# Two-layer graph attention on eight cores: the last four loads halved, masks made load by load, the last half epilogue spread out

## The diff under test

The last four loads, not the last two, go as two transfers of 256 KB each (one for each step), with their rows laid out for it in memory. In row passes after the first, VectorE makes both masks of both steps of a load when it comes to the load's first step; for the halved loads it makes the two masks of one step at a time. Before, at each step t it made the minus mask of step t + 1 first and then the plus mask of step t. Both masks of step 11 of the last row pass now head the list of last masks; before, its minus mask was made in the loop. The pieces of the epilogue behind the last half pass's steps get new places, from steps 1 to 8 to steps 1 to 10, one scaling of the own sums moves from step 7 to 6, and for the last unit the scaling by LIFT comes behind the product.

```diff
-HALVED = 2
+HALVED = 4
...
-LAST_PLACES = dict(scale=1, alone=1, divide=1, centre=1, variance=2, guess=2, cube=2, square=2, transpose=2,
-                   keep_xt=4, project=4, keep_h=6, project_2=6, keep_h_2=6, exps=11, products=8, split_1=8)
+LAST_PLACES = dict(scale=1, alone=1, divide=2, centre=2, variance=3, guess=3, cube=4, square=4, transpose=4,
+                   keep_xt=5, project=6, keep_h=7, project_2=7, keep_h_2=8, exps=12, products=9, split_1=10)
...
-OWN_SCALE = (5, 7)
+OWN_SCALE = (5, 6)
...
             def multiply_plus(u):
                 bs = in_group(u)
                 dve.wait_ge(exp_out, 2 + u)
-                ts(fac_1[:, 3, bs], fac_1[:, 3, bs], LIFT, None, ALU.mult).then_inc(lifted, 1)
+                if u < LAST_UNIT:
+                    ts(fac_1[:, 3, bs], fac_1[:, 3, bs], LIFT, None, ALU.mult).then_inc(lifted, 1)
                 ins = tt(stage[:, 0, bs, :], h1[:, bs, :], wide(fac_1[:, 2, bs], FE, blocks=UNITS[u][2]), ALU.mult)
-                if u == LAST_UNIT:
+                if u < LAST_UNIT:
+                    link(ins)
+                else:
                     ins.then_inc(last_product, 1)
-                else:
-                    link(ins)
+                    ts(fac_1[:, 3, bs], fac_1[:, 3, bs], LIFT, None, ALU.mult).then_inc(lifted, 1)
...
             for t, (n, kind, g, s) in enumerate(STEPS[:FINAL - AHEAD - 1]):
 
                 plus_to, minus_to = t + 1 + (s == 0 and n > 0), t + 2
+                if kind == "rows" and n > 0:
+                    plus_to = minus_to = t + 1 + (s * SB % JB == 0 and load_of(t) < GROUPS * BATCHES - HALVED)
                 while minus_done < minus_to or plus_done < plus_to:
...
-            make_plus(FINAL - AHEAD - 1)
-            for t in LAST_MASKS:
+            for t in [FINAL - AHEAD - 1, *LAST_MASKS]:
                 make_minus(t)
                 make_plus(t)
```

## What the kernel has to compute

```python
def layer0(h, adj, a):                       # 64 features
    e = h @ a[:D] + (h @ a[D:]).T
    e = where(e > 0, e, 0.2 * e)
    attention = softmax(where(adj > 0, e, -9e15), axis=1)
    return relu(attention @ h)

def layer1(x, adj, W, a):
    h = x @ W
    e = leaky_relu((h @ a1)[:, None] + (h @ a2)[None, :], 0.01)
    attention = softmax(where(adj > 0, e, -1e12), axis=1)
    return elu(attention @ h)

x = layernorm(x + layer0(x, adj, L0_a))
x = layernorm(x + layer1(x, adj, L1_W, L1_a))
```

## Baseline

| what | before |
|---|---|
| median of three runs | 850.03 us (848.01 to 851.23) |
| the profiled execution | 848.98 us, span 847.2 us |
| PE, matmuls | 725.2 us busy (86% of the span) |
| VectorE | 638.8 us (75%) |
| ScalarE | 671.6 us (79%) |
| adjacency by the software queue | 67.12 MB, 94.3% of the span on 16 engines |
| chain that ended last | DMA 43%, PE 22%, DVE 17%, ACT 11% |

### One profiled run, no edit

The page is one execution under the profiler, slowest core; times in us unless marked ns, Lnnn a source line. Parts: engine busy times, 40 slices in busy tenths (PEclk is TensorE's granted clock), DMA queues, the critical chain, the costliest instruction groups (busy, mean ns, idle before and its releaser), DMA issues.

```text
span 847.2 us, 21926 instructions; the slowest of 8 cores (844.3 to 847.2 us)
## 1 busy us (share of the span) xinstructions
PE 725.2 (86%) x9383; PEld 695.0 (82%) x9383; DVE 638.8 (75%) x1131; ACT 671.6 (79%) x788; POOL 165.5 (20%) x220
## 2 busy tenths in 40 slices
PE   1779798886898889999888869999988999987993
PEld 0579798786787779999877869999988999977993
DVE  4999987567576576966775476795889988858977
ACT  2968687776866779898776777989998899997962
POOL 3976301002011020111110020110201202111011
PEclk9799999999999999999999999999999999999997
DMA  8999999999999999999999999999999999999900
GB/s 147 86 87 83 86 87 86 88 88 86 87 86 87 86 87 87 86 88 87 87 87 87 86 88 85 79 83 89 88 87 88 87 87 86 86 82 87 79 3 13
DMA packets 20833, 71.01 MB, mean 84 GB/s; under 512 B 3584, under 2 KB 3712, under 8 KB 20608
## 3 DMA queue, kind: packets, MB, share of 16 engines
q0 software_dynamic: 18720, 67.12, 94.3%
q1 hardware_dynamic: 1472, 2.36, 0.9%
q10 hardware_dynamic: 544, 0.13, 0.1%
HBM read 270.66 MB, written 0.26 MB: 320 GB/s over the span
## 4 chain that ended last, share of the span: by engine, by line
DMA 43%; PE 22%; DVE 17%; ACT 11%; issue 5%; POOL 1%; SPq 0%; DVEq 0%; POOLq 0%
DMA adj_sb<-adj_t 41%; PE acc L602 21%; ACT minus_sb L750 11%; DVE plus_sb L877 4%; DVE minus_sb L870 3%; DMA x_sb<-x_rows 2%; DVE stage L935 1%; DVE stage L918 1%; DVE minus L884 1%; DVE plus L1053 1%; DVE stage L892 1%; DVE uv L1162 0%; PE acc L646 0%; DVE sum_part L1166 0%; DVE stage L932 0%
## 5 line engine op out<-in xcount | busy, mean ns | idle before, releaser
L750 ACT ACTIVATE minus_sb<-u_rows,uv 128x1024 int8<-128x1024 f32 (+1 forms) x640 | 574.1, 971 | 92.7 <-PE acc L602 80.3
L602 PE MATMUL acc<-plus,plus_sb 128*128 128x195 bf16 x4480 | 436.2, 250 | 84.9 <-DVE plus_sb L877 81.1
L602 PEld LDWEIGHTS acc<-plus,plus_sb 128*128 128x128 fp8e4 x4480 | 382.7, 98 | 109.1 <-issue 103.6
L602 PE MATMUL acc<-minus,minus_sb 128*128 128x130 f16 x4544 | 314.3, 222 | 0.4 <-DVE stage L909 0.4
L602 PEld LDWEIGHTS acc<-minus,minus_sb 128*128 128x128 fp8e4 x4544 | 287.5, 98 | 1.1 <-DVE stage L909 0.6
L870 DVE TENSOR_TENSOR minus_sb<-minus_sb,adj_sb 128x1024 int16<-128x1024 int16 x224 | 161.9, 725 | 132.4 <-DMA adj_sb<-adj_t 121.9
L877 DVE TENSOR_TENSOR plus_sb<-adj_sb,minus_sb 128x1024 int16<-128x1024 int16 x224 | 158.4, 709 | 17.1 <-PE acc L602 16.7
L420 POOL DMA_DIRECT2D adj_sb<-adj_t x110 | 57.2, 520 | 572.4 <-DVE plus_sb L877 568.6
L750 ACT ACTIVATE minus_sb<-u_rows,other_uv 128x1024 int8<-128x1024 f32 x48 | 51.8, 1141 | 8.3 <-PE acc L602 5.5
L870 DVE TENSOR_TENSOR minus_sb<-minus_sb,own_adj 128x1024 int16<-128x1024 int16 x60 | 49.4, 830 | 4.5 <-ACT minus_sb L750 4.4
L877 DVE TENSOR_TENSOR plus_sb<-own_adj,minus_sb 128x1024 int16<-128x1024 int16 x56 | 40.5, 724 | 6.9 <-PE acc L602 6.8
(11 more groups left out here) (177 smaller groups left out, 396.0 us busy)
## 6 DMA issues: line engine op xcount, KB each, us to landing
adj_sb<-adj_t POOLq DMA_DIRECT2D x110, 512.0 KB, 28.8
own_adj<-adj_t POOLq DMA_DIRECT2D x16, 512.0 KB, 33.7
x_sb<-x_rows SPq DMA_DIRECT2D x1, 1024.0 KB, 14.9
adj_sb<-adj_t POOLq DMA_DIRECT2D x4, 256.0 KB, 27.6
x_sb<-x_rows SPq DMA_DIRECT2D x1, 768.0 KB, 8.7
x_sb<-x_rows SPq DMA_DIRECT2D x1, 256.0 KB, 4.8
out<-stage SPq DMA_DIRECT2D x1, 256.0 KB, 2.9
a_row<-a_row ACTq DMA_DIRECT2D x1, 64.0 KB, 5.5
```

The source lines that it names most:

```text
L602: ins = nc.tensor.matmul(acc[:, bank + b // per_bank, place:place + cols], masks[:, j, column:column + P], parts[:, first + j, :, :].rearr ...
L750: ins = nc.scalar.activation(rows_view(t, minus_slot(t))[:, j, :], row, ACT.Sign, bias=v)
```

## On the chip

Change in run time: -0.22%.

The change makes the kernel 0.2% faster: 848.22 us median (847.08 to 850.02) against 850.06 us (848.01 to 852.68) in 38 runs each, ratio 0.9978 with a 95% interval of 0.9973 to 0.9984. In microseconds that is 1.9 less, 1.4 to 2.3 by the interval. The profiled execution after has a span of 846.0 us (847.2 before).

What follows compares the result with a forecast made beforehand. The prediction took adjacency loads up to about 796 us, then TensorE, to bound the kernel where the change acts. 850.0 us less 2.2 us of slack at step 15 gave 847.8 us, range 845.3 to 850.6 us.

Steps and rivals of the forecast that it cites:

- TensorE could have begun earlier; its masks wait behind the next load: In the last row pass, step 9's plus mask came at 796.27 us, behind a minus mask waiting for load 125.
- The last landing limits what can be won: At step 15, starting about 810.2 us, only its slack over the mask, some 2.2 us, can be won.
- Nothing changes behind step 15: After step 15's mask, nine steps of 2.2 us and 1.3 us remain; the 16 us after TensorE stay.
- The spread epilogue is the same work on time that waits for loads: Epilogue pieces at new places: the same work, on VectorE time that waits for loads; no term in the sum.
- Loads bound the earlier passes, so the new order brings nothing there: Earlier passes: masks come sooner, but loads bound those too; no term in the sum.
- The doubled number of small transfers could bring the last landing 5 us later: Adverse case at the tail: last landing some 5 us later, about 853 us; chance 0.07 for slower by over 0.5%.

## Looking back

### Why the prediction was right, and which steps were off

I forecast 847.8 us from 850.0 us, 2.2 us less; the kernel took 848.22 us, 1.9 us less (1.4 to 2.3).

**Main cause.** TensorE reached the last step of the last row pass (step 15, whose mask needs the last half load) 2.80 us after its mask was ready before, and 0.35 us after it with the change, as means over eight cores. That is 2.45 us won: VectorE made the masks ahead of step 15 sooner, so TensorE came to it with less work left. Behind it 0.79 us were given back: TensorE needed 23.42 us instead of 22.63 us from step 15 to its end. 2.45 - 0.79 = 1.66 us, and the stretch from the last landing to the end of the span shrank from 40.51 to 38.88 us, 1.63 us, on the scale of the timed 1.9 us.

**"TensorE could have begun earlier; its masks wait behind the next load."** Right that it could, and mostly wrong on what held it. TensorE starts step 9, the step ahead of load 125, 9.5 us before the last landing in the kernel before and 14.8 us before it with the change, as means over eight cores; on the slowest cores that is 797.10 and 793.11 us. But load 125 was not alone in holding step 9's plus mask. In the kernel before, VectorE waited 1.33 us in the mean for the whole of load 124 and then worked without a rest, 2.9 us of it on the product and split of the epilogue's columns, which stood between the masks of step 8 and the plus mask of step 9. On the slowest core that work ended at 795.62 us and load 125 landed at 795.63 us, a tie; on the seven others the load had been there 0.03 to 1.39 us before VectorE was free. Three runs divide the 5.2 us gained at step 9. The four halved loads alone bring 1.4 us, since load 124's first half no longer keeps VectorE waiting; they cut the 2.80 us at step 15 to 1.44 us and saved 0.9 us (0.0 to 1.9). The new order of masks with the swapped scaling, but at the old places, brings 0.6 us more, and the new places the other 3.3 us. At step 15, where the last landing caps the gain, the same three take 1.36, 0.46 and 0.63 us off the 2.80 us. These are shares in this sequence of edits; another sequence could divide them otherwise.

**"The last landing limits what can be won."** Right, and it is why 4.0 us at step 9 became 1.9 us at step 15. The lag that can be removed was mis-sized, though: I took 2.2 us a step and got 2.2 us of slack. A step takes 2.31 us in the trace, and the same core had 3.03 us. I had divided the 34 us up to 831.08 us by 15 steps, but that stretch holds 440 of their 480 mask matmuls; TensorE does the last 40 until 833.6 us. Two neighbouring starts of a step (797.10 and 799.41 us) give the number at once. By the Trainium skill (TensorE: Matmul & The Clock Gate, Back-to-back issue gap) a matmul of N columns at full clock is followed by the next after N/2.4 + 2.5 ns, in its formula for an isolated one. For 16 of 195 and 16 of 130 columns an estimate from it is 2.25 us; the trace has 2.31 us, at a granted clock of 1.00. The same section's measured 81 ns for a stream of weight loads and matmuls at N = 128 does not hold here: 16 minus matmuls of 130 columns start within 0.93 us, 58 ns each.

**"Nothing changes behind step 15."** This step failed. I judged the swap of the scaling by LIFT and the product not at all, although it is in the diff and lies in the last unit's chain. With the swap, GpSimd's product waits 0.45 us for the scaling, ScalarE waits 0.80 us for GpSimd, and the masks of the last two own steps reach TensorE late. With the scaling put first again the changed kernel's stretch behind step 15 took 22.75 instead of 23.42 us; with the swap alone in the kernel before it took 23.30 instead of 22.63 us. The two errors, 0.25 us too little won and 0.8 us given back unseen, partly cancelled, so the total was nearer than the steps deserved; that part is luck.

**"The spread epilogue is the same work on time that waits for loads."** Wrong in its consequence. With the old places the changed kernel kept only 0.7 us (-0.1 to 1.4) of the saving, and its stretch behind the landing was 0.55 us longer. At the old places 2.9 us of product and split stand in front of step 9's plus mask, under the old order of masks as under the new one, and under the new one TensorE also waits 2.9 us for a copy of transposed rows on seven of eight cores. Whether the new places would help under the old order was not run; there the minus mask of step 10, ahead of that plus mask, would still have to wait for load 125.

**"Loads bound the earlier passes, so the new order brings nothing there."** Right, as far as the runs resolve it. With the new order in the last row pass only, the kernel saved 1.5 us (0.8 to 2.3) and its stretch behind the landing was the same 38.89 us. The other passes' new order lengthens a load's time from issue to landing from 28.5 to 32.8 us and leaves the 87 GB/s as they are.

**"The doubled number of small transfers could bring the last landing 5 us later."** It did not: 804.99 us before, 805.54 us after, 805.16 us with the halved loads alone, as means over eight cores.

**The parts need each other.** With only the last two loads halved, the changed kernel saved 0.2 us (from 1.0 saved to 0.7 lost). The masks of steps 10 and 11 then waited for the whole of load 125 until 796.16 us, VectorE had 11.5 us of work, with one gap of 0.46 us, ahead of step 15's, and the landing was no longer what it waited for. The Trainium skill (Perfetto Trace Analysis, Optimization Strategy) says to look for the gaps on the engine that should be busy, within the regime in question, and for what ends them. The trace agrees as far as it goes: the 1.61 us gap ahead of step 9, ended by a plus mask, pointed to the right place; what stood in front of that mask had to be read from VectorE's rows. But the sum of such gaps misleads. From 785 us on TensorE waited 2.0 us for masks with the change and 1.6 us before, on the slowest cores, and was ahead with it.

Left open: the new order of masks in the last pass by itself, without the further halved loads and the new places, was not run, nor were the new places under the old order, nor the move of one scaling of the own sums from step 7 to 6.

### What to carry to other kernels

When loads bound a kernel up to its tail, measure how far the consuming engine stands behind the last landing: that lag is all that earlier work can win, and it goes to nothing once the chain runs from the landing itself. Before you blame a load for a late mask, check whether the engine that makes the mask was idle: here it came straight from other work, and of the 5.2 us of head start at step 9, 3.3 us came with moving that work and 0.6 us with the order of the masks. Smaller last loads, the order and the places each gave a share, and with the last two loads only halved nearly all of the saving was gone. Read in the diff every swap of two operations that feed different engines: the one that feeds the longer path goes first, and a scaling of 0.16 us in the wrong place cost 0.67 us of TensorE's last stretch here, by the traces.

### What the runs showed of the hardware

More loads in flight brought no bandwidth: 32.8 against 28.5 us from issue to landing at 87 GB/s both. Transfers of 256 KB instead of 512 KB for the last four loads did not bring the last landing later by more than executions differ (805.16 against 804.99 us).

The last half load was awaited until 806.45 us in the kernel before although the queues were nearly empty by then, as the stretches before show (us, busy us and count of each engine, TensorE clock, DMA share, GB/s):

```profile
800.00:805.00 5.00, 5.00 (x72) 5.00 (x70) 4.78 (x8) 5.00 (x9) 0.00 (x0) 1.00 0.53 53
805.00:810.00 5.00, 5.00 (x71) 5.00 (x69) 3.83 (x6) 4.50 (x5) 0.00 (x0) 1.00 0.03 5
```

The mean share of the 16 engines was 0.53 and then 0.03, so at most a few of them were still at work when the last half load was signalled. The trace has sixteen landing signals for that half load, and they stand far apart: the first at 800.83 us, the last at 806.43 us, and VectorE starts 0.02 us behind the last. Over the eight cores the first and the last of the sixteen are 5.1 to 8.3 us apart before and 7.1 to 9.6 us with the change. So it is the last of the sixteen parts that sets the end of the wait. Why they finish so far apart stays open.
